# Moving half of the score matmuls behind the first phase of Q and K

### What does this kernel compute?

```python
# x (64, 256, 512), adj (256, 256); 8 heads of 64
h = relu(layernorm(x))
q, k, v = h @ Wq + bq, h @ Wk + bk, h @ Wv + bv
scores = einsum('bqhd,bkhd->bhqk', q, k) / sqrt(64) + (1 - adj) * -1e9
x = x + einsum('bhqk,bkhd->bqhd', softmax(scores), v) @ Wo + bo
h = relu(layernorm(x))
out = x + einsum('nm,bmd->bnd', adj, h) @ W1 + b1
```

### Which lines change?

In the four steps for which `short(g)` holds, the scores of query tile 0 stay at the head of the step, and those of tile 1 are issued behind the first phase of Q and K of step g + 2, ahead of the adjacency's product. The waits at the head stay with tile 0; the signal stays with tile 1's last matmuls.

```diff
-            def scores(g):
-                pe.wait_ge(drained["qk"], count_of(g, 1))
-                if g >= 1:
-                    pe.wait_ge(logit_ready, g * 2 * NT)
...
-                for t in range(NT):
+            def scores(g, tiles=range(NT)):
+                if tiles[0] == 0:
+                    pe.wait_ge(drained["qk"], count_of(g, 1))
+                    if g >= 1:
+                        pe.wait_ge(logit_ready, g * 2 * NT)
...
+                for t in tiles:
                     for n, (q_part, k_part) in enumerate(((Q_HI, K_HI), (Q_HI, K_LO), (Q_LO, K_HI))):
...
-                scores(g)
+                scores(g, range(0, 1) if short(g) else range(NT))
                 qk_phase(g + 2, 0, ALL_K)
+                if short(g):
+                    scores(g, range(1, NT))
```

More of the change, by code:

```diff
@@ L1175, in turn @@
                                     mm.then_inc(probT_filled, 1)
-            def scores(g):
-                pe.wait_ge(drained["qk"], count_of(g, 1))
-                if g >= 1:
-                    pe.wait_ge(logit_ready, g * 2 * NT)
[L1181 to L1186, removed]
-                for t in range(NT):
+            def scores(g, tiles=range(NT)):
[3 more added lines that the diff above has]
+                        pe.wait_ge(logit_ready, g * 2 * NT)
+                    if g % PAIRS == 2 and g // PAIRS + 1 < FIRST_BY_BLOCKS:
+                        pe.wait_ge(drained["ht"], count_of(g // PAIRS + 1, 1))
+                    if g == 3:
+                        pe.wait_ge(drained["adj"], count_of(0, 1))
+                for t in tiles:
                     for n, (q_part, k_part) in enumerate(((Q_HI, K_HI), (Q_HI, K_LO), (Q_LO, K_HI))):
```

### What does the profiler show before the change?

One profiled execution on the slowest core, in us unless ns is written; L12 is line 12 of the kernel. 1 busy time (PEld: TensorE's weight loads), 2 busy tenths in 40 slices (PEclk: granted clock), 3 DMA queues, 4 the chain that ended last, 5 costly groups with the idle time before them and its releaser, 6 DMA issues.

```text
span 331.4 us, 10622 instructions; the slowest of 8 cores (330.6 to 331.4 us)
## 1 busy us (share of the span) xinstructions
PE 325.0 (98%) x4239; PEld 299.3 (90%) x4239; DVE 260.6 (79%) x718; ACT 226.8 (68%) x591; POOL 198.9 (60%) x229
## 2 busy tenths in 40 slices
PE   8999999999999999999999999999999999999996
PEld 8899999999999999888898899889998989988885
DVE  4697868878779966999589986999687976768662
ACT  2778877877887667757776677775786577685340
POOL 2274856765478736586647855588476664574340
PEclk9999999999999999999999999999999999999999
DMA  7959500000001276545875458745744451000103
GB/s 171 288 178 219 164 4 2 2 3 4 2 0 36 51 149 217 161 135 138 208 221 149 127 131 238 192 130 141 215 156 109 129 175 40 0 4 1 65 2 126
DMA packets 26073, 37.13 MB, mean 112 GB/s; under 512 B 2332, under 2 KB 17704, under 8 KB 26024
## 3 DMA queue, kind: packets, MB, share of 16 engines
q1 hardware_dynamic: 25864, 35.93, 38.8%
q0 software_dynamic: 160, 0.52, 1.1%
HBM read 21.24 MB, written 15.20 MB: 110 GB/s over the span
## 4 chain that ended last, share of the span: by engine, by line
PE 83%; DVE 10%; ACT 3%; POOL 2%; issue 1%; DVEq 0%; POOLq 0%; ACTq 0%
PE dense L1105 36%; PE dense L1049 22%; PE probT L1212 8%; PE score L1191 5%; PE probT L1248 2%; PE dense L1372 2%; POOL prob L503 2%; PE probT L1173 2%; DVE logit L885 2%; DVE v L743 2%; DVE hT_lo L798 1%; PE score L1372 1%; PE score L1105 1%; DVE qk L786 1%; PE dense L1389 1%
## 5 line engine op out<-in xcount | busy, mean ns | idle before, releaser
L503 POOL TENSOR_TENSOR prob<-prob,rtotal 128x512 f32<-128x512 f32 x64 | 71.5, 1132 | 48.9 <-DVE rtotal L817 48.9
L674 ACT ACTIVATE prob<-logit,low 128x256 f32<-128x256 f32 x128 | 64.1, 504 | 16.6 <-DVE low L885 15.7
L1049 PE MATMUL dense<-hT_hi,wq_hi 64*128 64x256 f32 x208 | 58.7, 282 | 1.1 <-DVE hT_lo L798 0.8
L1049 PE MATMUL dense<-hT_hi,wk_hi 64*128 64x256 f32 x208 | 58.7, 282 | 0.0
L1049 PE MATMUL dense<-hT_lo,wk_hi 64*128 64x256 f32 x208 | 57.8, 278 | 0.0
L1049 PE MATMUL dense<-hT_hi,wq_lo 64*128 64x256 f32 x208 | 57.7, 277 | 0.0
L1049 PE MATMUL dense<-hT_lo,wq_hi 64*128 64x256 f32 x208 | 57.7, 277 | 0.0
L1049 PE MATMUL dense<-hT_hi,wk_lo 64*128 64x256 f32 x208 | 57.7, 277 | 0.0
L885 DVE CUSTOM_DVE_ANT_0 logit<-score,mask 128x256 f32<-128x256 f32 x128 | 47.3, 418 | 4.7 <-PE score L1191 4.5
L462 POOL TENSOR_TENSOR oT_lo<-omain,oT_hi 128x256 fp32r<-128x256 f32 x32 | 23.8, 744 | 35.7 <-ACT oT_hi L613 35.5
L609 ACT ACTIVATE orest<-probT 64x256 f32<-64x256 f32 x64 | 24.4, 382 | 29.8 <-PE probT L1212 28.9
(11 more groups left out here) (205 smaller groups left out, 1126.4 us busy)
## 6 DMA issues: line engine op xcount, KB each, us to landing
prob_aside<-stage SPq DMA_DIRECT2D x68, 128.0 KB, 2.6
stage<-prob_aside SPq DMA_DIRECT2D x17, 512.0 KB, 3.8
xr<-x SPq DMA_DIRECT2D x7, 512.0 KB, 6.2
out<-xr SPq DMA_DIRECT2D x7, 512.0 KB, 5.1
h_aside<-h_blocks SPq DMA_DIRECT2D x16, 128.0 KB, 3.3
h<-h_aside SPq DMA_DIRECT2D x4, 512.0 KB, 5.1
stage<-L_gnn_Wq SPq DMA_DIRECT2D x4, 256.0 KB, 6.2
stage<-L_gnn_Wk SPq DMA_DIRECT2D x4, 256.0 KB, 6.9
```

What stands on the lines that cost most here:

```text
L503: pool.tensor_tensor(prob[:, e, :, :, :], prob[:, e, :, :, :], rtotal[:, e * NT:(e + 1) * NT].unsqueeze(1).unsqueeze(3).to_broadcast((P, N ...
L674: act.activation(prob[:, e, :, t, :], logit[:, e, t, :].rearrange("p (m n) -> p m n", m=NT), ACT.Exp, bias=low[:, k:k + 1], scale=-1.0, ac ...
L1049: mm = pe.matmul(accs[part][:, 0:N], (wq, wk)[part][s][own, k, cols(c)], hT_of(n // PAIRS)[m][own, k, :], start=(phase == 0 and k == 0 and ...
```

### How long did it take before?

| | |
|---|---|
| time, median of 3 runs | 333.81 us (333.6 to 334.01) |
| profiled execution, slowest core | 331.4 us |
| spans of the 8 cores | 330.6 to 331.4 us |
| TensorE matmul busy | 325.0 us, 98% |
| VectorE busy | 260.6 us, 79% |
| ScalarE busy | 226.8 us, 68% |
| GpSimd busy | 198.9 us, 60% |
| granted TensorE clock of the cores | 0.999 to 1.000 |
| chain that ended last | TensorE 83%, VectorE 10%, ScalarE 3%, GpSimd 2% |

### What did the forecast say?

TensorE, busy 98% of the span, was taken as the bound, with the change acting through its one wait for VectorE. Four delays of 0.3 us, 1.2 us over 333.8, gave 335.0 us, range 334.2 to 335.7.

### What happened to the run time?

Change in run time: +0.35%.

The changed kernel takes 334.69 us (median of 5 runs, 334.53 to 335.26) against 333.81 us. Of the runs taken side by side the ratio is 1.0035, with a 95% interval of 1.0023 to 1.0047: slower by 0.8 to 1.6 us, 1.2 us in the middle.

A forecast was written before the change was run, and what follows sets the result against it.

The forecast's parts named there:

- TensorE gains nothing by the move: In steps 13, 17, 21, 25 six of twelve score matmuls move, none removed; the adjacency's product still starts about 165.64 us.
- the forecast's case for a faster kernel (333.4 us): Signal lands before VectorE finishes V, or waits absorb the delay; product starts 0.1 us sooner in four steps; 5% faster.
- The scores' signal, raised by the second tile's last matmul, overtakes V's drain: In step 17 the logits, at 165.58 us before, wait for TensorE until about 165.86, some 0.3 us late.
- The delay arrives whole at the wait for the last remainder of h: From logits to the matmul at 171.98 us the chain has no slack; 4 x 0.3 = 1.2 us over 333.8.
- TensorE pays only at that one wait: TensorE waits for VectorE four times, 0.8 us in all, before each batch's third-step Q and K; the change matters only there.
- GpSimd's or ScalarE's idle time might absorb the delay: Part of the strongest opposing case: their waits on the chain take up the late logits, leading to 333.4 us.

### Why was the prediction right?

The forecast was 335.0 us, in a range of 334.2 to 335.7, with slower the likeliest; measured were 334.69 us and a ratio of 1.0035, which is 1.2 us.

1. **TensorE gains nothing by the move.** Right, and for one reason more than the forecast gave. The adjacency's product starts 2.20 us behind the step's first score matmul before and 2.21 us after. In both kernels it starts 0.05 to 0.06 us behind the end of V's drain, whose PSUM banks it takes over, and TensorE is held there for about 0.07 us (an estimate from the pairs ahead of it). So the start could not have moved ahead by 0.1 us per step, on which the forecast's case for a faster kernel (333.4 us) rested.
2. **The scores' signal, raised by the second tile's last matmul, overtakes V's drain as what VectorE waits for, and the logits start 0.3 us late.** Right, and this is the main cause of the loss. They start 2.06 us behind the first score before, 2.36 us after. That the size came out is in part luck. The forecast put the logits 0.22 us behind the start of the adjacency's product, at 2.42 us in the step; they start 0.15 us behind it, at 2.36, since TensorE was through with the tile about 0.07 us ahead of the product, which V's drain held. And it took 165.58, the end of V's drain on the chain, for their start before, 2.14 us in the step; the timeline has it at 165.50, 2.06 us. Both readings were late, by 0.06 and 0.08 us, and the difference, forecast as 0.28 us, was 0.30. With no matmul moved and VectorE alone made to wait for the place at which the changed kernel signals, the kernel took 335.36 us against 333.74. With the second tile put 6 matmuls earlier, so that its signal came no later than V's drain, it took 333.74 us, no loss at all. The Trainium skill, "Trainium Architecture — The Big Picture", section "Inside one NeuronCore", says that the engines run in parallel and synchronize only through semaphores; the run of 335.36 us agrees, since a wait for a signal alone, with TensorE's work and order untouched, made the loss.
3. **The delay arrives whole at the wait for the last remainder of h.** Right: the next Q and K stand at 8.54 us before and 8.85 us after, 0.31 us per step, and the third steps of successive batches are 38.55 us apart instead of 38.24. The sum was 4 x 0.3 = 1.2 us, the trace gives 4 x 0.31 = 1.24. The medians differ by 0.9 us, the ratio says 1.2, with an interval of 0.8 to 1.6.
4. **TensorE pays only at that one wait.** Missed in its details. The forecast left out that the remainder of the probabilities is made on the same delayed chain, between the logits and the sums: about 0.2 us of the 0.31 per step was lost there, ahead of attention (the next scores start 7.68 us behind the step's first score, not 7.46). The sum was not touched. With attention moved behind the adjacency's rows that loss was gone (7.45 us) and the wait in front of Q and K grew by as much (8.85 us again); the kernel took 335.29 us, no faster. Two waits that hang on the same late chain, in one engine's order, are not added: the last one sets the time.
5. **GpSimd's or ScalarE's idle time might absorb the delay** (the way to 333.4 us). It did not: GpSimd began its scaling 4.28 us behind the first score before and 4.59 after, 0.31 us late, with its wait for the sums grown from 1.65 to 1.96 us, and the transpose behind it waited 0.9 us in both traces. Idle time of an engine on the chain is no slack in it.

A signal of its own for the first tile was not tried, so what it would give is not shown. Both tiles of a head share a PSUM bank, which TensorE would still write while VectorE reads it; whether that is sound, no run here shows.

### What carries over to other kernels?

When one semaphore covers two pieces of work, moving the second piece moves the signal for both: compare the new moment of the signal with what its reader is busy with or waits for anyway (here V's drain), and only what lies past that costs, once per step. Here 18 matmuls in between were free and 24 cost 0.3 us each time. Where an engine is 98% busy, measure a loss by the distance between the same matmul in successive iterations (38.24 to 38.55 us), since the list of its waits can show a fifth of it (0.2 us of 1.24 here). The same list hides a short hold such as the one behind V's drain: compare the start of a matmul with the end of what it depends on.

### What did the runs show of the hardware?

After a wait that held TensorE, its first matmul pairs come further apart than in a full stream. The pairs of attention start 0.12 us apart before the change (168.54, 168.66), but the first two 0.20 us apart after it (169.52, 169.72), when they had been held; in front of Q and K the first two are 0.23 us apart (171.98, 172.21) where a stream has 0.12. The same 0.23 us stands at the head of the adjacency's product before the change (165.64, 165.87), which V's drain held. The Trainium skill, "TensorE: Matmul & The Clock Gate", section "Step-by-step: what each phase is for", says that weight loads are pulled ahead of matmuls in flight, while matmuls keep the program's order. The trace agrees for a stream: the load for the pair at 165.45 starts at 165.33, 0.12 us ahead. In the kernel before the change, the load starts together with its matmul where something held TensorE: at 165.64 behind V's drain, and at 171.98 in front of Q and K. The wider gap fits a load that could not be pulled ahead of a wait, as the weight load of Q and K is itself listed as waiting 0.4 us for the remainder of h in this step before the change, but no run here separated the two.

VectorE's start was dearer with one more wait: with TensorE's signal at the same place in its order, the logits started 0.11 us later with two waits in a row than with one (2.47 against 2.36 us from the step's first score; 2.46 to 2.49 against 2.36 to 2.37 over the four steps of all cores). The two signals were raised by different matmuls, the last of Q and K and the last score, and no run here separated that from the second wait.
